# Row maxima one head ahead, TensorE's batches written out, and the second query copy moved to ScalarE

### What is the reference?

```python
h = _layernorm(x1) * (1 + cb) + sb
q, k = heads of h @ w_q, h @ w_k                     # 8 heads of 64
gates = sigmoid(h @ w_gate)                          # 8 experts per head
sel = argmax(gates, axis=-1); gm = one_hot(sel) * gates
values = einsum('bhne,ehdk,bnd->bhnk', gm, value_experts, h)
sim = where(causal, -max, einsum('bhid,bhjd->bhij', q * SCALE, k))
out = einsum('bhij,bhjk->bhik', softmax(sim), values)
out = einsum('bhne,ehkd,bhnk->bhnd', gm, output_experts, out).sum(axis=1)
x = x1 + gb * out
```

### What does the change do?

The maxima of head 1 move from the values stage to head 0, those of head 2 from head 0 to head 1; every head from 0 to 6 now makes those of the next head. Head 1 takes the order of work of heads 2 to 6, the last head gets one of its own, and the row of maxima of head 1 is turned at the end of head 0. ScalarE makes `q_hm`'s copy of the upper queries, from the projections in `qk`, where VectorE made it from `q_hl`. The two small steps ahead of the output of a head, the reciprocal and its product with the gate, leave the reciprocal in PSUM in place of SBUF. TensorE's four batches are written out one behind the other, with counts known when the program is built.

```diff
-NARROW_ORDER = (
-    ("max", (0, 1)), ("values", (0, 1, 2)), ("score", (0,)), ("max", (2, 3)), ("score", (1,)), ("values", (3,)),
...
+LAST_ORDER = (
+    ("values", (0, 1, 2)), ("score", (0, 1)), ("values", (3,)), ("score", (2, 3)), ("values", (4,)), ("score", (4, 5)),
+    ("values", (5,)), ("score", (6, 7)), ("values", (6, 7)),
 )
 FIRST_ORDER = (
-    ("score", (0,)), ("score", (1,)), ("max", (0, 1)), ("score", (2,)), ("max", (2, 3)), ("score", (3,)),
-    ("max", (4, 5)), ("score", (4, 5)), ("max", (6, 7)), ("score", (6, 7)),
+    ("score", (0,)), ("max", (0, 1)), ("score", (1,)), ("max", (2,)), ("score", (2,)), ("max", (3,)), ("score", (3,)),
+    ("max", (4, 5)), ("score", (4,)), ("max", (6, 7)), ("score", (5, 6, 7)), ("row", ()),
 )
-VALUES_MAX = {10 + 3 * i: divmod(i, T) for i in range(2 * T)}
+VALUES_MAX = {10 + 5 * i: i for i in range(T)}
+VALUES_ROW = 49
         def max_slot(h, t):
-            return bank(4, 2) if h < 2 else bank(1, 2) if t >= 4 else bank(0)
+            return bank(4, 2) if h == 0 else bank(1, 2) if t >= 4 else bank(0)
...
+        class FixedCounts:
+            def __call__(self, sem, count):
+                count += any(sem is s for s in one_ahead.values()) + (self.batch + self.ahead) * per_batch[id(sem)]
+                assert count > 0
+                return count
...
 # ScalarE
+                def upper_queries(h):
+                    if h >= 2:
+                        act.wait_ge(score_ps, upto(score_ps, T * (h - 1)))
+                    nc.scalar.activation(q_hm[own(h), h % 2, :], qk[own(h), 0, h // 2, :],
+                                         ACT.Copy).then_inc(q_hm_ready, 1)
...
+                    if n in (16, 46):
+                        upper_queries(n // 46)
...
+                        if n == 5 and 2 <= h + 1 < H:
+                            upper_queries(h + 1)
 # VectorE
-                def upper_queries(h):
...
-                    v.tensor_copy(q_hm[own(h), h % 2, :], q_hl[own(h), h % 3, :].bitcast(f32)).then_inc(q_hm_ready, 1)
...
-                    link(v.reciprocal(rden[:, half, :], src[:, :, K]))
+                    link(v.reciprocal(src[:, :, K], src[:, :, K]))
                     g = gate[:].rearrange("p (t h) -> p t h", h=H)[:, 4 * half:4 * half + 4, h]
-                    link(v.tensor_tensor(rden[:, half, :], rden[:, half, :], g, ALU.mult))
+                    link(v.tensor_tensor(rden[:, half, :], src[:, :, K], g, ALU.mult))
...
+                maxima(1, range(4))
                 lower_queries(2)
-                maxima(2, range(T))
+                maxima(1, range(4, T))
+                max_row(1)
                 for h in range(1, H):
-                    if 3 <= h + 1 < H:
+                    if h + 1 < H:
                         maxima(h + 1, range(T))
...
 # TensorE
-            upto = Counts(pe)
+            upto = FixedCounts()
...
-                    for what, ns in HEAD_ORDER if 2 <= h < H - 1 else NARROW_ORDER if h else FIRST_ORDER:
-                        if what == "max" and (h == 0 or 3 <= h + 1 < H):
-                            max_tiles(h + 1 if h else 2, ns)
+                    for what, ns in HEAD_ORDER if 1 <= h < H - 1 else LAST_ORDER if h else FIRST_ORDER:
+                        if what == "max":
+                            max_tiles(h + 1, ns)
...
-            upto.enter_loop()
-            with pe.Fori(0, B - 1):
-                batch(False)
-            batch(True)
+            for b in range(B):
+                batch(b == B - 1)
```

More of the change, by code:

```diff
@@ L42 @@
 )
-NARROW_ORDER = (
-    ("max", (0, 1)), ("values", (0, 1, 2)), ("score", (0,)), ("max", (2, 3)), ("score", (1,)), ("values", (3,)),
-    ("score", (2, 3)), ("max", (4, 5)), ("values", (4,)), ("score", (4, 5)), ("max", (6, 7)), ("values", (5,)),
-    ("score", (6, 7)), ("row", ()), ("values", (6, 7)),
+LAST_ORDER = (
+    ("values", (0, 1, 2)), ("score", (0, 1)), ("values", (3,)), ("score", (2, 3)), ("values", (4,)), ("score", (4, 5)),
+    ("values", (5,)), ("score", (6, 7)), ("values", (6, 7)),
 )
 FIRST_ORDER = (
-    ("score", (0,)), ("score", (1,)), ("max", (0, 1)), ("score", (2,)), ("max", (2, 3)), ("score", (3,)),
-    ("max", (4, 5)), ("score", (4, 5)), ("max", (6, 7)), ("score", (6, 7)),
+    ("score", (0,)), ("max", (0, 1)), ("score", (1,)), ("max", (2,)), ("score", (2,)), ("max", (3,)), ("score", (3,)),
+    ("max", (4, 5)), ("score", (4,)), ("max", (6, 7)), ("score", (5, 6, 7)), ("row", ()),
 )
@@ L58 @@
 PROJECTED = {2: 2, 5: 3, 8: 4, 14: 5, 22: 6, 30: 7}
-VALUES_MAX = {10 + 3 * i: divmod(i, T) for i in range(2 * T)}
-VALUES_ROW = {10 + 3 * (T - 1) + 2: 0, 10 + 3 * (2 * T - 1) + 2: 1}
+VALUES_MAX = {10 + 5 * i: i for i in range(T)}
+VALUES_ROW = 49
 P_AT = [128 * (T * j - j * (j - 1) // 2) for j in range(T + 1)]
@@ L293, in row_slot @@
         def row_slot(h):
-            return bank((4, 7)[h] if h < 2 else 0)[0:T, 0:128]
+            return bank(0 if h else 4)[0:T, 0:128]
         def value_slot(n):
@@ L333, in next_batch, with __init__ @@
                     self.eng.reg_add(register, register, per)
+        class FixedCounts:
+            def __init__(self):
+                self.batch, self.ahead = 0, 0
+            def __call__(self, sem, count):
+                count += any(sem is s for s in one_ahead.values()) + (self.batch + self.ahead) * per_batch[id(sem)]
+                assert count > 0
+                return count
+            def next_batch(self):
+                self.batch += 1
         @block.sync
@@ L768, in lower_queries @@
                                     q_hl[own(h), h % 3, :].bitcast(f32), ALU.subtract).then_inc(q_lo_ready, 1)
-                def upper_queries(h):
-                    if h >= 2:
-                        dve.wait_ge(score_ps, upto(score_ps, T * (h - 1)))
-                    v.tensor_copy(q_hm[own(h), h % 2, :], q_hl[own(h), h % 3, :].bitcast(f32)).then_inc(q_hm_ready, 1)
                 for n, (t, e) in enumerate(VALUE_ORDER):
@@ L787, in batch @@
                     if n in VALUES_MAX:
-                        maxima(VALUES_MAX[n][0], (VALUES_MAX[n][1],))
-                    if n in VALUES_ROW:
-                        max_row(VALUES_ROW[n])
+                        maxima(0, (VALUES_MAX[n],))
+                    if n == VALUES_ROW:
+                        max_row(0)
                     if n == 6:
                         lower_queries(0)
-                        upper_queries(0)
                     if n == 30:
                         lower_queries(1)
-                    if n == 53:
-                        upper_queries(1)
                 v.memset(v_sb[:, :, :, K:K + 1], 1.0).then_inc(mask_ready, 1)
@@ L809, in heads_out @@
                                     ALU.mult).then_inc(o_ready, 1)
+                maxima(1, range(4))
                 lower_queries(2)
-                maxima(2, range(T))
+                maxima(1, range(4, T))
+                max_row(1)
                 for h in range(1, H):
-                    if 3 <= h + 1 < H:
+                    if h + 1 < H:
                         maxima(h + 1, range(T))
-                    elif h + 1 < H:
-                        upper_queries(h + 1)
                     if h + 2 < H:
                         lower_queries(h + 2)
-                    if 3 <= h + 1 < H:
+                    if h + 1 < H:
                         max_row(h + 1)
@@ L829, in batch @@
                     heads_out(h - 1, 0)
[L830 to L833, removed]
                     heads_out(h - 1, 1)
@@ L1036, in max_tile @@
                         pe.wait_ge(proj_ready, upto(proj_ready, 1))
[L1037 to L1040, removed]
+                    elif h == 0:
+                        pe.wait_ge(max_ready, upto(max_ready, n))
                     elif n >= 2:
@@ L1062, in max_row @@
                     pe.wait_ge(max_ready, upto(max_ready, T * (h + 1)))
-                    if h == 1:
-                        pe.wait_ge(maxrow_in, upto(maxrow_in, 16))
-                        pe.wait_ge(proj_ready, upto(proj_ready, 2 * HP))
                     nc.tensor.transpose(row_slot(h), m8[:, h % 2, :], ident).then_inc(maxrow_ps, 1)
@@ L1134, in batch @@
                     if n in VALUES_MAX:
-                        max_tiles(VALUES_MAX[n][0], (VALUES_MAX[n][1],))
-                    if n in VALUES_ROW:
-                        max_row(VALUES_ROW[n])
+                        max_tiles(0, (VALUES_MAX[n],))
+                    if n == VALUES_ROW:
+                        max_row(0)
                 pe.wait_ge(val_picked, upto(val_picked, T * (E - 1)))
                 pe.wait_ge(val_first, upto(val_first, T))
-                pe.wait_ge(max_ready, upto(max_ready, 2 * T))
+                pe.wait_ge(max_ready, upto(max_ready, T))
                 for h in range(H):
@@ L1145, in batch @@
                         pe.wait_ge(mask_ready, upto(mask_ready, 1))
-                        pe.wait_ge(maxrow_ready, upto(maxrow_ready, 2))
```

(9 more changed lines are left out.)

### What does the profiler show before the change?

How to read it: one execution, slowest core, us unless ns; L and a number is a source line. 1 busy time by engine, 2 the same in 40 slices (tenths; PEclk the granted TensorE clock), 3 DMA queues, 4 the chain that set the end, 5 groups by cost and what they waited for, 6 DMA issues and landing times.

```text
span 1039.9 us, 23349 instructions
## 1 busy us (share of the span) xinstructions
PE 958.5 (92%) x8128; PEld 683.7 (66%) x8128; DVE 760.0 (73%) x1499; ACT 372.9 (36%) x486; POOL 234.9 (23%) x350
## 2 busy tenths in 40 slices
PE   6499889999999989999999989989999998999997
PEld 4477677775558767776546767778555776777643
DVE  4679878766768968866786886886667897786553
ACT  2352265432043255642114316544202424663100
POOL 2601443210000253330000144331001024332000
PEclk9699999999999999999999999999999999999999
DMA  9200000000200000000020000000020000000000
GB/s 253 107 3 1 1 2 3 3 2 1 101 22 2 1 2 3 1 3 2 0 101 23 1 1 2 3 2 3 1 76 26 1 1 1 3 3 3 2 0 21
DMA packets 15409, 20.44 MB, mean 20 GB/s; under 512 B 1345, under 2 KB 14018, under 8 KB 14658
## 3 DMA queue, kind: packets, MB, share of 16 engines
q1 hardware_dynamic: 15154, 18.54, 5.9%
q10 hardware_dynamic: 144, 0.39, 0.1%
HBM read 14.60 MB, written 4.19 MB: 18 GB/s over the span
## 4 chain that ended last, share of the span: by engine, by line
PE 81%; DVE 7%; issue 6%; ACT 3%; POOL 2%; DMA 1%; DVEq 0%; ACTq 0%; SPq 0%; POOLq 0%
PE PS L1202 21%; PE PS L1085 13%; PE PS L1104 11%; PE PS L1054 7%; PE PS L1129 5%; PE PS L1131 5%; PE PS L1130 5%; PE PS L1027 4%; PE PS L939 4%; DVE rden L806 3%; ACT p_sb L582 1%; PE PS L953 1%; PE PS L956 1%; DVE v_sb L786 1%; POOL v_lo L397 1%
## 5 line engine op out<-in xcount | busy, mean ns | idle before, releaser
L582 ACT ACTIVATE p_sb<-PS 128x1024 f32<-128x1024 f32 (+7 forms) x256 | 156.7, 648 | 206.8 <-PE PS L1085 204.9
L1202 PE MATMUL PS<-qk,o_w 128*128 128x512 f32 x512 | 228.7, 596 | 0.5 <-DVE o_sb L807 0.5
L754 DVE CUSTOM_DVE_ANT_0 PS<-PS,causal_row 128x640 f32<-128x640 f32 (+7 forms) x256 | 191.4, 776 | 48.4 <-PE PS L1054 48.1
L853 DVE SCALAR_TENSOR_TENSOR qk<-PS,qk 128x1024 f32<-128x1024 f32 x128 | 149.5, 1217 | 36.8 <-PE PS L1176 35.9
L1202 PEld LDWEIGHTS PS<-qk,o_w 128*128 128x128 f32 x512 | 93.8, 190 | 107.6 <-issue 101.6
L786 DVE COPY_PREDICATED v_sb<-p_sb,PS 128x512 f32<-128x512 uint32 x224 | 152.9, 737 | 10.6 <-PE PS L1131 8.7
L1104 PE MATMUL PS<-v_sb,p_sb 128*64 128x65 f32 x4608 | 153.5, 224 | 0.0
L1104 PEld LDWEIGHTS PS<-v_sb,p_sb 128*64 128x64 f32 x4608 | 141.4, 138 | 18.3 <-issue 15.8
L1054 PE MATMUL PS<-k_hh,q_hl 128*128 128x512 f32 (+3 forms) x384 | 116.1, 363 | 27.0 <-DVE m L754 27.0
L1085 PE MATMUL PS<-q_hl,k_hh 128*128 128x512 f32 (+3 forms) x384 | 119.8, 366 | 13.2 <-DVE v_sb L786 6.2
L418 POOL TENSOR_SCALAR_AFFINE_SELECT p_sb<-p_sb 128x128 f32<-128x128 f32 x256 | 73.8, 299 | 231.8 <-ACT p_sb L582 229.3
(11 more groups left out here) (142 smaller groups left out, 992.1 us busy)
## 6 DMA issues: line engine op xcount, KB each, us to landing
v_lo<-v_lower SPq DMA_DIRECT2D x3, 2048.0 KB, 7.9
x_sb<-x SPq DMA_DIRECT2D x4, 512.0 KB, 4.7
qk<-v_exp SPq DMA_DIRECT2D x1, 2048.0 KB, 9.9
o_w<-o_exp SPq DMA_DIRECT2D x4, 512.0 KB, 13.8
v_lower<-v_lo SPq DMA_DIRECT2D x1, 2048.0 KB, 6.2
out<-v_sb SPq DMA_DIRECT2D x4, 512.0 KB, 3.0
qk<-consts SPq DMA_DIRECT2D x1, 640.0 KB, 9.8
q_hm<-mrow SPq DMA_DIRECT2D x32, 4.0 KB
```

What stands on the lines that cost most here:

```text
L582: nc.scalar.activation(p_sb[:, h % 2, P_AT[j]:P_AT[j + 1]], src, ACT.Exp, scale=SCALE).then_inc(prob_ready, 1)
L754: v.tensor_tensor_reduce(keys_of, keys_of, causal_row[:, N - 128 * (t + 1):N], 1.0, -3e38, ALU.add, ALU.max, m8[:, h % 2, t:t + 1]).then_i ...
L853: v.scalar_tensor_tensor(z[:, n % Z_SLOTS, :], bank(4, 2), float(e), oT[:, p % 2, :], ALU.is_equal, ALU.mult).then_inc(z_ready, 1)
L1202: last = mm(bank(i), o_w[:, n, :], z[:, n % Z_SLOTS, i * 512:(i + 1) * 512], start=n == 0, stop=n == HP * E - 1)
```

### How fast was the old version?

| what | us |
|---|---|
| time, median of three runs | 1042.97 |
| the profiled execution's own time | 1041.78 |
| span of the profiled execution | 1039.9 |
| TensorE busy | 958.5 (92%) |
| VectorE busy | 760.0 (73%) |
| ScalarE busy | 372.9 (36%) |
| GpSimd busy | 234.9 (23%) |
| chain that ended last | PE 81%, DVE 7%, issue 6%, ACT 3%, POOL 2%, DMA 1% |
| of it, DVE rden at line 806 | 3% |

### What was expected?

TensorE was taken to set the end, waiting for VectorE where the change acts. Full heads 18, values stage 18 and counts 8, less 16 for head 1, gave 28 us, hence 1015 us, range 1000 to 1032.

### Did it help?

The kernel now needs 2.8% less time.

The changed kernel takes 1012.73 us (median of four runs, 1012.39 to 1012.97) against 1042.87 for the kernel before in the same comparison: a ratio of 0.9716, 95% interval 0.9699 to 0.9733, or 30.1 us less. The profiled execution has a span of 1011.2 us, 28.7 less than the one before.

A forecast was written before the change was run, and what follows sets the result against it.

The forecast's parts named there:

- The product falls below 0.3 us and a full head from 13.5 to about 12.6: VectorE's gate product, 814 ns, with one operand in PSUM: 0.9 us for each of five heads and four batches, 18 us.
- The values stage loses 4.5 us per batch: Values stage: eight maxima and two copies leave VectorE, TensorE loses about 3.6 us of rough scores; 18 us in all.
- Head 1 pays 16 us in all: Head 1: eight maxima lift 10.5 us to about 12.6, the row's unhidden store adds some 2; 4 us per batch.
- Constant counts save 8 us.: TensorE's waits on constants were to save part of the chain's 6% "issue", counted as 8 us.
- ScalarE has room for the copies.: ScalarE's 32 new copies were to fit in its idle time.
- The strongest way to end slower: TensorE's written-out stream stalls on instruction loading and the row's store stops head 1 5 us or more: about 1050 us; slower 0.07.

### Why was the prediction right, and where its sum was put together wrongly?

The kernel was forecast at 1015 us, 1000 to 1032, and took 1012.7. **The main cause is one VectorE instruction of four columns, which waited for GpSimd.** The product of a head's reciprocals with its gates read two operands in SBUF, and where it began while GpSimd subtracted two SBUF tensors (the lower keys of a head) it did not finish until that was done: 24 of 64 products took 1.88 us in place of 0.17. The next head's maxima stood behind it in VectorE's queue, and TensorE behind the maxima: its rough score tiles, from which the maxima are taken, waited 27.0 us for VectorE before and 7.0 after. With the reciprocal left in PSUM the product has one operand in SBUF, and takes 0.16 us whether GpSimd works or not. Putting the SBUF operand back into the changed kernel cost 21.8 us (1034.55 us, and those waits rose to 29.3). Leaving the reciprocal in PSUM, as the only edit to the kernel before, gave 19.3 us of the 30.1 (1022.94 us, waits 4.4). Cutting GpSimd's instruction in four in the changed kernel, with the operand back in SBUF, gave nearly all of the 21.8 us back (1013.71 us).

The Trainium skill states it, page "SBUF — State Buffer", section "Who interferes with whom": a VectorE instruction with two SBUF inputs contends with a GpSimd instruction that reads SBUF, one with at most one SBUF input (outside the two-port modes) does not, and what the two share is locked, not divided. The trace agrees: 1.88 us with two operands in SBUF, 0.75 where GpSimd's instruction was cut in quarters, and 0.16 with one operand in PSUM.

Step by step:

- *The product falls below 0.3 us and a full head from 13.5 to about 12.6, 18 us in all.* Right in its mechanism, and too small: heads 2 to 6 went from 276.0 to 251.7 us in sum, 24.3 us. 13.5 was read off one head; the mean of the twenty was 13.8, and it is 12.6 now, as forecast. A full head ends at TensorE's own work, 12.4 of 12.5 us.
- *The values stage loses 4.5 us per batch, 18 in all, because eight maxima and two copies leave VectorE there.* The size was right, 18.5, and not all of it was the maxima's: with the old order and all else changed the four stages took 249.9 us of 255.6, so the maxima's move gave 12.8. The other 5.7 came with the copies or the counts (with the product from PSUM alone the stages took 255.7), and no run tells these two apart there.
- *Head 1 pays 16 us in all: 2.1 per batch for eight more maxima and 2 for a row of maxima with nothing to hide its store behind.* The sum came out, 16.1, but not where it was put: 10.8 fall in head 0 and 5.3 in head 1, so head 1 pays 1.3 per batch and not 4.1. Its 10.5 us "without maxima" were read off a stretch that starts 2.8 us behind its first score; from first score to first score it took 11.1, and it takes 12.4 now. In head 0 the same number of maxima is made as before, but for the next head: their reductions, the row and its store must now all be done before head 1 may start. In the second batch the row was turned at 366.15 us and head 1's first score began at 368.62, with 24 small matmuls and one rough score tile between them. Within that head 0 TensorE stood 1.7 us for reductions, 0.7 ahead of the row and 0.85 where it waits for the store, for which the forecast had 2.
- *Constant counts save 8 us.* Too large, and taken from no row but the chain's 6% of "issue". The joints between batches, from the last expert matmul of one to the first gate matmul of the next, gave 3.1 us; with loop and registers back in the changed kernel the median was 6.0 higher (1018.7 us), in a wide spread (1015.65 to 1025.9). Late stores are a part of what the joints leave open: of the 96 stores of maxima in the three profiled runs with the loop, 8 landed 3.2 to 3.8 us after their issue, where 1.76 is usual; of the 160 in the five runs without it none took more than 2.8. Why, no run shows. That the chain's 6% of "issue" would shrink did not happen: it is 6% after.
- *ScalarE has room for the copies.* Right: with the copies back on VectorE the kernel took 1014.82 us, 2.1 more.

That the sum came within 2.3 us of the measured time is in part luck: the term for the full heads was 6.3 us too small and the one for the counts up to 4.9 too large, and the two errors nearly cancel.

The step that the sum hid: the gain in the values stage and the price in heads 0 and 1 belong to one edit, and the prediction booked them apart, 18 won and 16 paid, so that the order looked like a large term. Together they gain nothing: with the old order and the other three parts the kernel took 1009.65 us, 3.1 less than the changed one. The edit that comes first in the change's name did not make the kernel faster.

The strongest way to end slower, a written-out stream that stalls on its instructions together with a late store, did not show in the changed kernel: the joints got shorter, and TensorE stood 0.85 us at the start of head 1. A late store did show once where loop and registers were back, with a wait of 2.9 us.

### What carries over to other kernels?

Where instructions of one shape have a mean far above their minimum (here 814 ns against 165, for four columns), the engine is shown as busy, and yet they may be held by something: look at what other engines run when the long ones end. If an instruction of GpSimd ends with them, take one SBUF operand away or cut GpSimd's instruction; both worked here. Work moved to a stage where an engine has room is a gain only net of the stage that it moves into, so book both sides of one move as one term. When several edits come together, undo each alone: here two lines that the change's name leaves out carried two thirds of it.

### What did the runs show of the hardware?

TensorE's granted clock may be part of the price of head 0's new idle time. In head 0 TensorE is busy for 9.4 of 12.7 us, where it was 8.4 of 10.0. In the changed kernel head 1 ran at full clock (2.4 GHz) in all four batches and took 12.4 us; in the profiled run with TensorE's loop and registers back, about 3.4 us at its start ran at half (1.2 GHz) in all four, and it took 13.5. Over the five profiled kernels with the new order the clock fell there in 7 of 20 batches, over the three with the old order in none of 12; that the idle time is the cause is not shown. A fall also came where TensorE had been busy throughout, in the experts stage of the changed kernel's second batch (the stretch before it and the one of the fall: start:end, its us, the busy us of TensorE, its weight loads, VectorE, ScalarE and GpSimd with their instructions, then the granted clock):

```profile
460.40:470.60 10.20, 10.20 (x44) 5.50 (x40) 5.87 (x11) 1.02 (x1) 0.00 (x0) 1.00 0.00 0
470.60:474.00 3.40, 3.40 (x11) 2.54 (x11) 0.00 (x0) 1.11 (x2) 0.00 (x0) 0.50 0.00 0
```

That batch's experts stage took 75.0 us where those of the first and third took 73.4, so a fall costs 1.1 to 1.6 us here. What decides in which batch it comes was not tried.

Which of VectorE and GpSimd was held went by which of them came first. At the start of head 1 VectorE's lower queries, another subtraction of two SBUF tensors, meet GpSimd's lower keys. In the kernel before, VectorE was 0.18 us ahead in all four batches: it took its 1.22 us, and GpSimd took 3.27 in place of 2.38. In the run with the old order and the other three parts, GpSimd was 0.26 us ahead in all four: it took 2.36 us, and VectorE 3.18. The timelines of the second batch, of the kernel before and of that run:

```profile
379.41 1.22 DVE L767 TENSOR_TENSOR q_hl<-qk,q_hl 64x1024 fp32r<-64x1024 f32 x1 [0.29 <-ACT q_hl L538]
379.59 3.27 POOL L409 TENSOR_TENSOR k_l<-qk,k_hh 64x1024 fp32r<-64x1024 f32 x1 [0.32 <-POOL p_sb L418]
...
369.53 2.36 POOL L426 TENSOR_TENSOR k_l<-qk,k_hh 64x1024 fp32r<-64x1024 f32 x1 [0.32 <-POOL p_sb L435]
369.80 3.17 DVE L795 TENSOR_TENSOR q_hl<-qk,q_hl 64x1024 fp32r<-64x1024 f32 x1 [0.88 <-ACT q_hl L555]
```

Lower keys also took longer under VectorE's copies of the upper queries: with the copies back on VectorE in the changed kernel, the 24 lower keys that overlapped a copy took 2.55 us in the mean, the other 8 took 2.36.
